# Softmax denominators of the first layer: row sums by VectorE in place of products with ones on TensorE

## The edit

The 16 products with ones of each attention go, with the pack entry `ones_by_half`. VectorE sums each row of `dA` per head (four reductions), takes the reciprocals with each head's value spread over its 16 features (`rdx`, 119x256), and TensorE turns `rdx` in two transposes into the PSUM bank where the denominators stood, behind the products with `v`. ScalarE copies it to `rdT` with one copy in place of Ln and Exp. The numbers of `PLACES` are all new, with two more steps of `front` on TensorE and eight more on VectorE.

```diff
 # TensorE, front
                         for half in (0, 1):
                             for q in range(4):
                                 hd = 8 * c + 2 * q + half
-                                last = mm(PS[u][32 * q:32 * q + 32, 1, c * TOK:c * TOK + tk], C["ones_by_half"][:tk, half * 32:(half + 1) * 32],
-                                          pT[u][:tk, hd * TOK:hd * TOK + tk], start=(half == 0), stop=(half == 1))
-                        if c == KC - 1:
-                            last.then_inc(rden, 1)
-                        for half in (0, 1):
-                            for q in range(4):
-                                hd = 8 * c + 2 * q + half
                                 last = mm(PS[u][32 * q:32 * q + 32, 0, c * TOK:c * TOK + tk], vS[u][:tk, hd * 32:(hd + 1) * 32],
                                           pT[u][:tk, hd * TOK:hd * TOK + tk], start=(half == 0), stop=(half == 1))
                     last.then_inc(av, 1)
                     yield
+                    pe.wait_ge(rden_ready, nth(i, k, 2, u))
+                    for c in range(KC):
+                        last = tp(PS[u][:, 1, c * TOK:c * TOK + tk], rdx[u][:tk, c * 128:(c + 1) * 128], C["turner"][:tk, :tk])
+                    last.then_inc(rden, 1)
+                    yield
                     pe.wait_ge(attended, nth(i, k, 2, u))
 # ScalarE, front
                     act.wait_ge(rden, nth(i, k, 2, u))
-                    rd = view(rdT[u][:], 0, [TOK, KC], [1, tk])
-                    own.mark(A(rd, view(PS[u][:, 1, :], 0, [TOK, KC], [1, tk]), ACT.Ln))
-                    own.wait()
-                    A(rd, rd, ACT.Exp, scale=-1.0).then_inc(rden_copied, 1)
+                    A(view(rdT[u][:], 0, [TOK, KC], [1, tk]), view(PS[u][:, 1, :], 0, [TOK, KC], [1, tk]), ACT.Copy).then_inc(rden_copied, 1)
 # VectorE, front, between the row maxima and the copy of the turned heads
+                    for b in range(4):
+                        yield
+                        dve.wait_ge(exped, nth(i, 4 * k + b, 8, u))
+                        mark(V.tensor_reduce(rden_q[u][:tk, 4 * b:4 * b + 4], view(dA[u][:tk], 4 * b * TOK, [TOK, 4], [1, tk]), AX.X, ALU.add))
+                    wait()
+                    V.reciprocal(view(rdx[u][:tk], 0, [D0, H0], [1, D0]), view(rden_q[u][:tk], 0, [1, H0], [0, D0])).then_inc(rden_ready, 1)
                     yield
                     dve.wait_ge(p_turned, nth(i, 2 * k + 1, 4, u))
 # PLACES: every list of numbers replaced
```

More of the change, by code:

```diff
@@ L83 @@
     "l0": [("wqk0", KC * 2 * E), ("wv0", KC * E), ("wo0", KC * E), ("bqk0", 4), ("bv0", E), ("bo0", E),
-           ("headmask", 2), ("ones_by_half", 64),
+           ("headmask", 2),
            ("wqk1", KC * 2 * E), ("wv1", KC * E), ("wo1", KC * E), ("bqk1", 4), ("bv1", E), ("bo1", E),
@@ L118 @@
     "pe": {
[L119 to L135, removed]
@@ L136 @@
-        "shared": (-64.4, -58.4, -52, -3.4, 1.5, 26.3, 50.2, 54.1, 62.7, 77.5, 88.2, 183.3),
+        "begin_first": (250, 496.4, 557.8, 636.8, 785.6),
+        "front_first": (-449.4, -313.5, -308, -308, -297.2, -268.2, -265.2, -250.3, -246.2, -244.9, -241, -194.5, -85.9,
+                        -50.3, -35.7, -6.8, 2, 22.6, 65.4, 65.4, 66.3, 66.3, 122.3, 148, 170, 193.4, 302.2, 427),
+        "back": (-306.5, -305.7, -258.9, -253.3, -206.5, -159.6, -154.8, -110.1, -66.9, -47.4, -42.7, -42.4, -30.7,
+                 -21.2, -7, 8.4, 51.7, 52.8, 55.3, 58.8, 89.3, 91.9, 122.2, 125.4, 158.7, 172.8),
@@ new lines @@
+        "begin": (337.7, 450.5, 458.8, 494.9, 707.7),
+        "front": (-418.5, -323.5, -238.1, -167, -156.2, -141, -134.1, -61.6, -6.7, 17.6, 30, 34.2, 40.1, 48.2, 99.8,
+                  124.1, 133.3, 135.4, 152.8, 152.8, 179.6, 183.7, 247.3, 311.2, 375.7, 385.4, 385.4, 409),
+        "route": (308.9, 317, 366.1),
+        "back_mid": (-332.1, -229.7, -168.1, -150, -109.8, -69.1, -43.7, 6.9, 34.6, 40.9, 64.3, 69.3, 69.5, 70.5, 71.3,
+                     72.3, 84.4, 84.4, 84.4, 161.7, 178.4, 184.6, 188.8, 190.6, 249.2, 267.9),
@@ new lines @@
+        "front_last": (-486, -457.7, -253.6, -73.9, -45.5, -8.2, 0.9, 24.3, 61.8, 61.8, 67.3, 77, 118.2, 135.5, 201.6, 222.7,
+                       222.7, 233.1, 258.5, 259.2, 274.7, 314, 406.7, 406.7, 428.5, 435.9, 441.1, 494.9),
+        "route_mid": (288.8, 318.2, 436.9),
+        "back_last": (-69.8, -67.3, -62.2, -49.5, -33.2, -28.4, -28.4, 5.1, 29.4, 54.2, 54.2, 64.5, 69.1, 82.2, 96.4, 98.8,
+                      103, 103.2, 107.3, 107.3, 112.1, 112.1, 119.6, 119.6, 137.5, 189.8),
+        "route_last": (189.9, 189.9, 189.9),
@@ L137 @@
+        "shared": (-89.5, -82.8, -70.1, 40.4, 57.1, 63.5, 67.5, 101.3, 124.8, 134.4, 195.5, 216.6),
     },
     "act": {
[L139 to L156, removed]
+        "begin_first": (237.6, 260),
+        "front_first": (-571.3, -523.4, -403.4, -383.9, -374, -280.7, -273.6, -268.2, -184, -127.6, -114.5, -100.2, -94.6,
+                        -20.6, 27, 91.8, 117.6, 137.5),
@@ new lines @@
+        "back": (-276.3, -165.6, -110.1, -80.7, -77, -77, -62.8, -61.5, -61.5, -50.5, -37.2, -33.2, -28.5, -27.7,
+                 -27.7, -16.6, 39.9, 130, 159.6),
+        "begin": (325.9, 335.2),
+        "front": (-433.1, -271.2, -126.4, -87.5, -73.8, -52.4, -24.4, -11.6, -10.3, 83.1, 98.3, 111.5, 121.9, 145.6,
+                  157.4, 182.1, 264.7, 286.3),
+        "route": (246.9, 273.5),
+        "back_mid": (-317.5, -306.1, -292.1, -225.5, -169.2, -158.8, -154.3, -134.1, -114.7, -113.4, -103.5, -97.4, -97.1,
+                     -97.1, -68.8, -61.7, -49.9, -39.2, 39),
@@ L157 @@
+        "front_last": (-455.5, -371.9, -318.8, -248.1, -235.2, -128.5, -104, -81.9, -45.5, -41.6, -31, -31, -31, -22.3, 12.5,
+                       44.9, 81.3, 217.6),
+        "route_mid": (58.3, 196.8),
+        "back_last": (-111.6, -95, -88.9, -67.1, -54.2, -54, -54, -54, -54, -0.6, 41.1, 54, 54, 61.1, 63.3, 85.4, 102.6,
+                      107.5, 121.2),
+        "route_last": (121.3, 121.3),
+        "shared": (-95.3, -45.9, -42.9, -19.3, 59, 65.2, 113.6, 229.3),
     },
     "pool": {
-        "begin_first": (97.2,),
@@ L160 @@
[L160 to L168, removed]
@@ L169 @@
-        "route_last": (157.1,),
+        "begin_first": (129.5,),
+        "front_first": (-432.7, -153.1, -27.4, 90.3, 130, 497.7),
+        "back": (-393.9, -267.6, -260, -256.2, -234.4, -216.4, -178, -163.1, -117.6, -55.5),
+        "begin": (-4.7,),
+        "front": (-453.6, -364.7, -326.5, -97.8, 73.9, 82.4),
+        "route": (27.5,),
+        "back_mid": (-466.6, -428.8, -389.5, -351.7, -330.5, -324.6, -298, -285.1, -129.8, -14.1),
+        "front_last": (-545.1, -403.2, -129.6, -129.6, 100.1, 184),
@@ L170 @@
+        "route_mid": (-14,),
+        "back_last": (-269.4, -245.9, -239.7, -231, -225.3, -208.4, -208.4, -143.9, -132.1, -124.8),
+        "route_last": (61.4,),
         "shared": (),
@@ L172 @@
     "dve": {
[L173 to L189, removed]
+        "begin_first": (650.4, 706.9, 815.9, 834.8),
+        "front_first": (-497, -459.9, -459.9, -459.3, -415.2, -360.2, -360.2, -326.3, -316.1, -314.5, -290.8, -277.7, -255.7,
+                        -248.1, -242.2, -241.4, -126.1, -125.9, -93.6, -6, 2.3, 16.2, 35.6, 73.6, 76.2, 144.2, 237.8, 317.1,
+                        378.7, 538.3, 601.1, 726.6, 726.6, 939.5),
@@ new lines @@
+        "back": (-380.1, -298.2, -288.4, -243, -223.5, -207, -123.5, -94.8, -70.4, 29.3, 84, 181, 265.7, 313.3, 437.4,
+                 509.6),
+        "begin": (553.2, 644, 783.9, 784.9),
+        "front": (-482.5, -362.5, -352.7, -337.9, -324.9, -272.5, -262.2, -244.5, -214.2, -143.2, -120.1, -84.7, 49.2,
+                  57.9, 64.6, 69.5, 108.2, 118.1, 156.8, 168.6, 199.2, 208.3, 264.4, 277.6, 351.1, 432.2, 476.1, 536.5,
+                  537, 549.2, 641.1, 688.8, 745.7, 855.9),
+        "route": (541.6, 546.3, 561.1),
@@ new lines @@
+        "back_mid": (-375, -350, -338.4, -300.7, -270.8, -229.3, -110.9, -80.2, -73.9, -40.6, -28.5, 1.7, 65.5, 111.6,
+                     271.5, 387.3),
+        "front_last": (-500.8, -493.5, -486.5, -464.3, -420, -345.9, -345.9, -327, -290.4, -233.1, -183.8, -84.6, -36.2,
+                       -35.6, -16, 1.9, 29.3, 40.4, 56.8, 56.9, 90.9, 91, 100.4, 118.5, 232.9, 267.1, 496.4, 503.5, 680.6,
+                       731.3, 756.7, 779.6, 829.8, 1011.2),
+        "route_mid": (512.7, 541.7, 765.6),
@@ L190 @@
+        "back_last": (-59.3, -57.6, -33.3, -17.1, 13.9, 30.4, 30.4, 69.2, 82.9, 84, 97.5, 103.5, 121.9, 150.8, 163.4, 209.3),
+        "route_last": (209.4, 209.4, 209.4),
+        "shared": (20.2, 30.8, 44.4, 55.5, 61.5, 71.8, 81.5, 113.2, 190.2, 204, 224.3, 251.9),
     },
@@ L322, in tower_kernel @@
         mxh = two("mxh", [128, H0])
+        rden_q = two("rden", [128, H0])
         nbq = [sb(f"minus_bq{k}", [128, KC]) for k in (0, 1)]
@@ L337, in tower_kernel @@
         qT = [U[u][:, 2 * SC:2 * SC + 2 * TOK] for u in (0, 1)]
```

(11 more changed lines are left out.)

## What the kernel has to compute

```
x = layernorm(tokens); q, k, v = split(x @ W_qkv)        # attention of L0
p = softmax(q @ k.T * scale)                             # 16 heads of 16 features
h = (p @ v) @ W_out
...                                                      # norm, residual
q, k = rope(norm(h)) ...; p = softmax(masked q @ k.T)    # attention of L0's feed-forward part
h = h + (p @ v) @ out_proj
...                                                      # experts of L0, L1 attention, L1 experts
```

## The kernel as it stood

| | |
|---|---|
| time, median of 3 runs (lowest to highest) | 942.39 us (941.77 to 944.01) |
| the profiled execution: its own time, its span | 947.41 us, 945.6 us |
| TensorE (PE) busy, share of the span | 808.0 us, 85% |
| VectorE (DVE) busy | 525.9 us, 56% |
| ScalarE (ACT) busy | 361.1 us, 38% |
| GpSimd (POOL) busy | 191.0 us, 20% |
| mean granted TensorE clock | 0.92 of full speed |

### One profiled run, no edit

How to read it: one execution, slowest core, us unless ns; L and a number is a source line. 1 busy time by engine, 2 the same in 40 slices (tenths; PEclk the granted TensorE clock), 3 DMA queues, 4 the chain that set the end, 5 groups by cost and what they waited for, 6 DMA issues and landing times. The chain is left out here.

```text
span 945.6 us, 17295 instructions
## 1 busy us (share of the span) xinstructions
PE 808.0 (85%) x6378; PEld 583.9 (62%) x6378; DVE 525.9 (56%) x1556; ACT 361.1 (38%) x1000; POOL 191.0 (20%) x238
## 2 busy tenths in 40 slices
PE   5778988978988879889879889879889699999992
PEld 3546757746756747757657667657367565666691
DVE  1346566575576665675665675754645445444434
ACT  1334514514515415425315335234142255555540
POOL 2001312221222222213113114123212100000035
PEclk8798998997999998989979999979799799999995
DMA  9870000001000010000010000020083211111113
GB/s 367 325 235 1 2 1 12 1 12 34 1 11 2 1 44 1 2 11 2 1 44 1 2 11 2 1 78 2 6 338 136 80 35 40 45 49 46 35 49 106
DMA packets 24969, 51.31 MB, mean 54 GB/s; under 512 B 3936, under 2 KB 20896, under 8 KB 23344
## 3 DMA queue, kind: packets, MB, share of 16 engines
q1 hardware_dynamic: 20896, 44.04, 13.0%
q0 software_dynamic: 3840, 4.49, 1.8%
q10 hardware_dynamic: 144, 1.57, 0.5%
HBM read 34.14 MB, written 15.93 MB: 53 GB/s over the span
## 5 line engine op out<-in xcount | busy, mean ns | idle before, releaser
L1542 PE MATMUL ps<-arena,xsT 128*128 x192 | 90.3, 592 | 0.0
L1041 POOL TENSOR_TENSOR rstd<-ve,roots 119x1 f32<-119x1 f32 (+1 forms) x60 | 35.8, 596 | 255.3 <-DVE ve L1126 255.0
L480 PE MATMUL ps<-arena,xT 128*119 128x256 f32 (+1 forms) x240 | 74.2, 437 | 14.3 <-DVE xT L1207 10.6
L597 PE MATMUL ps<-arena,xT 128*119 128x512 f32 (+1 forms) x160 | 83.2, 648 | 0.0
L844 ACT ACTIVATE xT<-ps 128x238 f32<-128x238 f32 x70 | 26.0, 371 | 109.2 <-PE ps L464 108.8
L480 PEld LDWEIGHTS ps<-arena,xT 128*119 128x119 f32 (+1 forms) x240 | 42.6, 199 | 30.0 <-DVE xT L1207 13.4
L1199 DVE TENSOR_REDUCE mxh<-ps 119x4 f32<-119x476 f32 (+1 forms) x80 | 45.5, 604 | 25.9 <-PE ps L551 25.2
L1668 POOL DMA_INDIRECT token_rows<-expert_out,posu x20 | 22.1, 1108 | 170.0 <-DMA expert_out<-y 164.2
L881 ACT ACTIVATE area<-ps,mxh 119x119 f32<-119x119 f32 (+1 forms) x160 | 39.8, 353 | 42.2 <-DVE mxh L1199 42.2
L881 ACT ACTIVATE arena<-ps,mxh 119x119 f32<-119x119 f32 x160 | 42.5, 385 | 27.4 <-DVE mxh L1199 27.4
L1542 PEld LDWEIGHTS ps<-arena,xsT 128*128 128x128 f32 x192 | 34.6, 190 | 24.2 <-issue 23.0
(11 more groups left out here) (323 smaller groups left out, 1783.2 us busy)
## 6 DMA issues: line engine op xcount, KB each, us to landing
arena<-in_experts SPq DMA_DIRECT2D x8, 1536.0 KB, 10.0
expert_rows<-zeros SPq DMA_DIRECT2D x8, 1152.0 KB, 11.7
arena<-in_l SPq DMA_DIRECT2D x1, 3882.0 KB, 27.3
arena<-in_patches SPq DMA_DIRECT2D x10, 357.0 KB, 4.0
xs<-expert_rows SPq DMA_DIRECT2D x24, 128.0 KB, 2.0
expert_out<-y SPq DMA_DIRECT2D x24, 128.0 KB, 1.7
arena<-in_l SPq DMA_DIRECT2D x1, 2789.0 KB, 12.7
arena<-in_l0f SPq DMA_DIRECT2D x1, 2700.0 KB, 18.6
```

The costliest lines, as they stand in the source:

```text
L480: last = mm(PS[u][:tk, bank, 0:n], xT[u][:, (at + c) * TOK:(at + c) * TOK + tk], w[:, c * n:(c + 1) * n], start=(c == 0), stop=(c == KC - 1))
L597: last = mm(PS[u][:tk, 1 + j % 3, :], xT[u][:, c * TOK:c * TOK + tk], C["w_exp0"][:, c * NE0 * E + j * 512:c * NE0 * E + (j + 1) * 512], s ...
L1041: G.tensor_tensor(rstd[u][:tk, :], ve[u][:tk, :], roots[:tk, 0:1], ALU.pow).then_inc(rstd_ready[half], 1)
L1542: last = mm(PS[u][:, 1 + p, :], xsT[u][:, c * 128:(c + 1) * 128], view(arena[:], e_at + (p * KC + c) * FF, [1, FF]), start=(c == 0), stop= ...
```

## Forecast, written ahead of the run

TensorE was taken to set the pace in the ten woven groups. From 942.4 us, 16.7 us saved on TensorE and 7 us given back to delays made about 933 us, 8 times in 10 between 922 and 947.

## Timing with the edit

Slower: a run takes 5.7% more time than it did.

| | before | after |
|---|---|---|
| time, median (lowest to highest) | 943.20 us (941.77 to 947.13) | 997.77 us (995.52 to 999.79) |
| ratio to before | 1 | 1.0571, 95% interval 1.0529 to 1.0613 |
| profiled execution: span | 945.6 us | 997.1 us |
| TensorE busy, records | 808.0 us, 6378 | 824.1 us, 5778 |
| VectorE busy | 525.9 us | 627.9 us |

The change made the kernel 5.7% slower, some 54 us, where 933 us was forecast. The page of the kernel after shows that TensorE has 600 records fewer and is busy 16 us longer, and that VectorE is busy 102 us longer.

A forecast was written before the change was run, and what follows sets the result against it.

The forecast's parts named there:

- The reciprocal's size: VectorE, each attention: one reciprocal of 256 elements, put at 0.4 to 0.65 us within about 3.1 us of new work.
- such delays: Reciprocal ahead of VectorE's copy, fewer holes for the other stream: 0.35 us an attention, 7 us in all given back.
- TensorE's saving comes off nearly in full: Ten woven groups: transposes replace products with ones, net 0.83 us an attention, 16.7 us for twenty, nearly all off the end.
- TensorE's busy share: Woven groups, steady 140 us: TensorE busy 122 us, VectorE 91, ScalarE 53, so TensorE was said to set the pace.
- The sums: VectorE, each attention: four row reductions of 0.65 us each, much of the added work falling into VectorE's existing waits.
- The other side: VectorE's in-order queue sets the pace; a third of 62 us idles TensorE: 946 us. Slower by over 0.3%: chance 0.22.

## Looking back

### Why the prediction was wrong

The main cause is the reciprocal. VectorE was to take the reciprocal of 256 spread elements for each attention, and it took 1.75 us; with a reciprocal of the 16 sums and a copy that spreads them (0.25 and 0.29 us) the kernel took 967.7 us instead of 997.8, so 30 of the 54 us lost are its. The rest, about 23 us, comes with the new order of each engine's instructions (all numbers of `PLACES` changed): the work of before in that order took 968.3 us, 1.0245 times before (1.0221 to 1.0268). The two shares hold for this way of taking the change apart. In the order of before, the kernel with row sums and the small reciprocal took 981.2 us and the one with the large reciprocal 994.7 us, so there the moved work alone costs about 37 us and the large reciprocal 13 more.

- **The reciprocal's size.** The forecast put it at 0.4 to 0.65 us, without a row of a reciprocal behind it. This is the term that was mis-sized: it took 1.754 us. From 16 to 256 columns the time rose from 0.253 us, 6.3 ns an element, where the copy of 256 took 0.29 us in all. The trace of before had a warning, as it holds reciprocals of one column (0.153 us) and one of ten (0.217 us), the two lines below. They differ by 7.1 ns for each of nine columns, and a straight line through them gives an estimate of 2.0 us for 256. The Trainium skill (VectorE: DVE Perf Modes, "First, the fixed hardware budget") says that the reciprocal runs as an iterated division with a repeat count of 8. That fits the trace in so far as the reciprocal took four times as long as a product of the same width (1.754 against 0.425 us); no run here shows the repeat count.

```profile
L1154 DVE RECIPROCAL rsum<-ssum 119x1 f32<-119x1 f32 x27 | 4.1, 153 | 0.0
...
L1710 DVE RECIPROCAL p_sum<-p_sum 119x10 f32<-119x10 f32 x1 | 0.2, 217 | 0.0
```

- **How it reached the end.** The forecast saw that the reciprocal stands ahead of VectorE's copy of the turned heads, and gave 7 us to such delays. In one attention this copy began 2.22 us after the turn was done, against 1.04 us with the small reciprocal; TensorE idled 1.07 us amid the products with v, and its granted clock then stood at 0.50 for longer, so that the output product took 2.06 us instead of 1.13. From 200 to 340 us the clock was 0.89, and 0.94 with the small reciprocal. Of the 33.5 us between the spans of these two kernels, 10.8 us are idle time of TensorE and 22.7 us are longer busy time with the same 5778 records. The forecast had no term for products that become slower, and that is the larger part. Both times came back when the small reciprocal took the place of the large one; how a delay turns into a lower clock was not taken apart.
- **TensorE's saving comes off nearly in full: wrong.** The sizes were right (1.22 us of products with ones, 0.42 us of transposes for 0.39 forecast), the step from them to the end was not. Without any of the new VectorE work, the kernel with the transposes took 967.8 us and the old work in the same order 968.3 us: of 16.7 us nothing came off. TensorE's busy share, 122 of 140 us, was taken for the sign that its work sets the pace. But with 600 records fewer TensorE was busy as long as before, 801.4 against 799.8 us, and idle about as long, 164.0 against 166.8 us, at a granted clock of 0.916 instead of 0.930: what was saved came back in slower products, above all those with 512 columns (684 against 617 ns). Why the clock fell stays open. Where GpSimd's two long products were cut short, the saving did show: 954.6 us with row sums and small reciprocal, against 962.8 to 978.9 us with the old work.
- **The order.** The forecast took the new order as neutral and had no term for it. It was worth 23 us by itself. In it TensorE idled 19.6 us more in a stretch of 560 us, 10 us of it before the scores, on VectorE's split of the keys. VectorE's 0.3 us operations, which last up to 1.97 us beside a GpSimd operation of 2.04 us, looked like the reason. With the GpSimd operations cut short these waits went, but the old work still took 1.0245 times before (1.0183 to 1.0307). With the row sums and the small reciprocal the cut did gain 13 us. Why exactly this order is slower with the old work stays open.
- **The old order is no way out.** The changed work in the order of before took 994.7 us, and 981.2 us with the small reciprocal; TensorE's products with v waited there 23.6 and 15.4 us in 560 us for the copy of the turned heads. Other placings of the new steps weren't tried.
- **The sums: right in the new order.** The forecast let much of them fall into VectorE's waits. The four row sums (0.64 us each, for 0.65 forecast) with the small reciprocal and the copy are 3.1 us for an attention, 62 us of VectorE's time, and in the new order the kernel with them took the same time as the one without (967.7 and 967.8 us). In the old order they were not free, as said above.
- **The other side.** The rival in the forecast was that VectorE's in-order queue becomes the pace-setter, a third of its added 62 us reaching TensorE as idle time, which gave 946 us. It named the queue rightly, as the copy stood behind the reciprocal. But it counted idle time alone, and had the same reciprocal and the same saving of 16.7 us in its sum.

### What to carry to other kernels

Cost an operation from rows of the same operation, at two widths where the trace has them: here one and ten columns of a reciprocal would have given about 2 us for 256, where 0.4 to 0.65 us was put. A reciprocal belongs before the spreading, not behind it: 0.25 us and 0.29 us for the copy here, against 1.75 us. A high busy share of TensorE doesn't prove that taking work from it saves time: look at the granted clock too, and where two streams hand over to each other all the time, ask which wait ends last, and what a longer operation in an in-order queue holds up behind it. A change that comes with a new order is two changes, to be timed apart.

### What the runs showed of the hardware

- VectorE's reciprocal of fp32 at 119 rows took 0.153 us for 1 column, 0.217 us for 10, 0.253 us for 16 and 1.754 us for 256.
- A VectorE product of 119x128 with both operands in SBUF took 0.30 us alone and 1.97 us beside a GpSimd product of 2.04 us. The Trainium skill (SBUF — State Buffer, "SBUF: two separate sides") says that a VectorE operation with two SBUF inputs and a GpSimd operation that reads SBUF share a pair of ports, which the one that starts first holds for its whole instruction, while the other is blocked. The trace agrees: the VectorE product started 0.23 us after the GpSimd product and ended 0.16 us after it. Cutting GpSimd's two long products short was worth 13 us with row sums and small reciprocal in the new order, 5 us in the kernel before, and nothing that shows with the old work in the new order.
- TensorE's granted clock was lower where work was taken from it: in the new order the kernel without the products with ones, and with no new work on VectorE, ran at 0.916, the one with them at 0.930, in the same time (967.8 and 968.3 us). After the whole change TensorE was busy 824 us with 600 records fewer, against 808 us, at 0.889 against 0.92.
